# A mixture-of-experts kernel: FFN output buffer two units deep, gathers issued one behind each scatter-add

**Trace summary.** How to read it: one execution, slowest core, us unless ns; L and a number is a source line. 1 busy time by engine, 2 the same in 40 slices (tenths; PEclk the granted TensorE clock), 3 DMA queues, 4 the chain that set the end, 5 groups by cost and what they waited for, 6 DMA issues and landing times. The chain is left out here.

```text
span 644.2 us, 10970 instructions
## 1 busy us (share of the span) xinstructions
PE 529.2 (82%) x3437; PEld 492.0 (76%) x3437; DVE 403.3 (63%) x991; ACT 202.6 (31%) x452; POOL 330.0 (51%) x365
## 2 busy tenths in 40 slices
PE   5976861749999979898899879996998699979970
PEld 3755740429999978898899779985998698979960
DVE  5688799835776575468545764567465856575410
ACT  1245461305343431244123422332332332323200
POOL 6156557025464466346735574546554656555322
PEclk9999785557999989897989898998999799999995
DMA  6245543302223332423242333233323331212221
GB/s 190 96 152 175 166 149 114 109 25 72 72 46 83 54 102 42 91 48 98 43 98 46 98 70 76 51 81 102 52 43 84 104 54 37 46 24 46 27 25 20
DMA packets 40076, 50.10 MB, mean 78 GB/s; under 512 B 4480, under 2 KB 35816, under 8 KB 40048
## 3 DMA queue, kind: packets, MB, share of 16 engines
q0 software_dynamic: 13232, 18.05, 17.2%
q1 hardware_dynamic: 22592, 27.38, 13.2%
q10 hardware_dynamic: 4224, 4.33, 2.0%
HBM read 32.14 MB, written 17.60 MB: 77 GB/s over the span
## 5 line engine op out<-in xcount | busy, mean ns | idle before, releaser
L521 POOL DMA_INDIRECT out_dram<-y_out,unit_token x72 | 116.3, 1615 | 191.6 <-DMA out_dram<-y_out,unit_token 147.4
L622 ACT ACTIVATE h_f<-bank,b1T 128x384 f32<-128x384 f32 (+1 forms) x192 | 107.4, 561 | 305.2 <-PE bank L1172 232.4
L1168 PE MATMUL bank<-in_hi,w_hi 128*128 128x384 f32 (+1 forms) x384 | 133.5, 348 | 42.0 <-ACT h_f L622 41.3
L1188 PE MATMUL bank<-w_hi,h_hi 128*128 128x256 f32 (+1 forms) x576 | 164.7, 286 | 0.5 <-DVE y_sum L976 0.5
L1189 PE MATMUL bank<-w_lo,h_hi 128*128 128x256 f32 (+1 forms) x576 | 162.2, 282 | 0.0
L1190 PE MATMUL bank<-w_hi,h_lo 128*128 128x256 f32 (+1 forms) x576 | 162.0, 281 | 0.0
L1169 PE MATMUL bank<-in_hi,w_lo 128*128 128x384 f32 (+1 forms) x384 | 131.5, 342 | 0.0
L1172 PE MATMUL bank<-in_lo,w_hi 128*128 128x384 f32 (+1 forms) x384 | 131.5, 342 | 0.0
L976 DVE TENSOR_TENSOR y_sum<-bank,b_wide 128x256 f32<-128x256 f32 (+1 forms) x72 | 30.1, 419 | 153.1 <-DMA out_dram<-y_out,unit_token 141.8
L1168 PEld LDWEIGHTS bank<-in_hi,w_hi 128*128 128x128 f32 x384 | 76.4, 199 | 46.0 <-ACT h_f L622 44.7
L1188 PEld LDWEIGHTS bank<-w_hi,h_hi 128*128 128x128 f32 (+1 forms) x576 | 105.6, 183 | 1.2 <-DVE y_sum L976 0.7
(11 more groups left out here) (168 smaller groups left out, 523.8 us busy)
## 6 DMA issues: line engine op xcount, KB each, us to landing
w_raw<-in_L_ffn_W_dram SPq DMA_DIRECT2D x16, 1024.0 KB, 5.4
rows_scratch<-rows ACTq DMA_DIRECT2D x8, 528.0 KB, 3.1
x_sb<-in_x_dram SPq DMA_DIRECT2D x16, 256.0 KB, 2.9
out_dram<-x SPq DMA_DIRECT2D x16, 256.0 KB, 3.0
gathered<-rows_scratch,unit_token POOLq DMA_INDIRECT x72, 2.8
out_dram<-y_out,unit_token POOLq DMA_INDIRECT x72, 3.9
b_wide<-in_L_ffn_b_dram SPq DMA_DIRECT2D x8, 128.0 KB, 3.1
wq_sb<-in_L_xattn_Wq_dram SPq DMA_DIRECT2D x1, 256.0 KB, 3.6
```

Source lines behind the costliest of these rows:

```text
L521: pool.indirect_dma_start(out[:, :], bass.IndirectOffsetOnAxis(ap=unit_token[0:n_rows, u, j:j + 1], axis=0), y_out[0:n_rows, j, :], None, ...
L622: act.activation(h_f32[:, chunk % 3, 0:N], ps_up[chunk % 3][:, 0:N], ACT.Gelu, bias=cols(b1T, HC * e + c, 1)).then_inc(gelu_made, 1)
L1168: pe.matmul(to, w1_hi[par][:, k, cut], hi, start=(k == 0), stop=False)
L1188: pe.matmul(to, hi, w2_hi[par][:, c, :], start=(c == 0), stop=False)
```

**Starting point.**

| what | value |
|---|---|
| measured time, median of 3 runs | 641.57 us (639.41 to 643.0) |
| profiled execution, its span | 644.2 us |
| PE, DVE, ACT, POOL busy, share of the span | 82%, 63%, 31%, 51% |
| turns of units 3 to 23, first and last start | 183.3 and 590.4 us |
| start to start of matmuls without a wait, up and down | 0.175 and 0.12 us |
| gather and scatter-add, median from issue to landing | 2.8 and 3.9 us |
| idle of VectorE before the last unit's y, until the scatter-add before had landed | 11.36 us |
| last scatter-add issued | 637.98 us |

**Computes.**

```python
x = x + xattn(layernorm(x), ctx_768, Wq, bq, Wk, bk, Wv, bv)
xf = layernorm(x).reshape(T, D)                      # T 4096, D 256
gates = softmax(xf @ Wg.T); topw, topi = top_k(gates, 2)
buf = zeros((E, C + 1, D)).at[e_ord, pos].add(xf[tok_ord])[:, :C]
h = gelu(einsum('ecd,edh->ech', buf, W1) + b1)       # H 1024
y = einsum('ech,ehd->ecd', h, W2) + b2
out = x + sum over k of topw[k] * y[the token's slot]  # dropped tokens add nothing
```

**Change tried.**

`y_out` gets a second half, chosen by the unit's parity, and VectorE's y of a unit waits for the scatter-adds of two units before instead of one. On POOL, a step begins with the copy of the indices and the weights' low parts; each gather of the unit three ahead now stands directly behind the scatter-add of the same tile number. The clearing of the spare output rows is cut into four transfers, so that the count starts at 4 (`landed`).

```diff
-        y_out = sb("y_out", [P, UT, D])
+        y_out = sb("y_out", [P, 2, UT, D])
+        def landed(tiles):
+            return 16 * (tiles + CLEARS)
...
+            def take_tokens(it, u):
                 unit = BODY * it + u
+                pool.tensor_copy(unit_token[:, u % BODY], cols(slot_token, UT * unit, UT)).then_inc(unit_token_made, 1)
+            def gather(it, u, j):
+                ring, index, n_rows = u % 3, u % BODY, tile_rows(u, j)
+                if j == 0:
+                    pool.wait_ge(unit_token_made, BODY * it + u + 1)
+                    pool.sem_inc(pool_waits, 1)
+                pool.indirect_dma_start(
+                    gathered[0:n_rows, ring, j, :], None, rows_dram[:, :],
+                    bass.IndirectOffsetOnAxis(ap=unit_token[0:n_rows, index, j:j + 1], axis=0),
+                ).then_inc(rows_in[ring], 16)
...
-                if not last or u + 3 < BODY:
-                    pool.wait_ge(turned, unit + 1)
-                    pool.wait_ge(gate_copied, unit + 1)
-                    gather(it, u + 3)
+                more = not last or u + 3 < BODY
+                if more:
+                    take_tokens(it, u + 3)
                 if not last or u < UE:
                     if u % UE == 0:
                         w1_low(e + 1, par)
...
-                    pool.wait_ge(y_added, 16 * (tile + 1))
+                    pool.wait_ge(y_added, landed(tile))
                     pool.sem_inc(pool_waits, 1)
                     pool.indirect_dma_start(
                         out[:, :], bass.IndirectOffsetOnAxis(ap=unit_token[0:n_rows, u, j:j + 1], axis=0),
-                        y_out[0:n_rows, j, :], None, compute_op=ALU.add,
+                        y_out[0:n_rows, u % 2, j, :], None, compute_op=ALU.add,
                     ).then_inc(y_added, 16)
+                    if more:
+                        if j == 0:
+                            pool.wait_ge(turned, unit + 1)
+                            pool.wait_ge(gate_copied, unit + 1)
+                        gather(it, u + 3, j)
...
-                dve.wait_ge(y_added, 16 * (UT * unit + 1))
+                dve.wait_ge(y_added, landed(UT * (unit - 1)))
```

More of the change, by code:

```diff
@@ L66, in xattn_moe @@
     CHOICES = TOP_K * E
+    CLEARS = 4
     assert KD == 2 and PB == 4 and ST % UT == 0 and UE == 3 and KEYS == 64 and P < CD <= 2 * P and TILES % 2 == 0
@@ L390, in _ @@
             steps_of_part3(sp, step3)
-            sp.wait_ge(y_added, 16 * (UT * UNITS + 1))
+            sp.wait_ge(y_added, landed(UT * UNITS))
         @block.gpsimd
@@ L406, in _ @@
             pool.wait_ge(zeroed, 2)
-            pool.dma_start(out[T:T + P, :], zeros[:, 0:D]).then_inc(y_added, 16)
+            for i in range(CLEARS):
+                part = slice(i * P // CLEARS, (i + 1) * P // CLEARS)
+                pool.dma_start(out[T + i * P // CLEARS:T + (i + 1) * P // CLEARS, :], zeros[part, 0:D]).then_inc(y_added, 16)
             const(pool.affine_select(out=ident[:], in_=ones[:], compare_op=ALU.is_equal, fill=0.0, base=0, pattern=[[-1, P]], channel_multiplier=1))
@@ L475, in _ @@
             w2_low(0, 0)
-            def gather(it, u):
-                ring, index = u % 3, u % BODY
+            def take_tokens(it, u):
                 unit = BODY * it + u
[L482 to L490, removed]
+                pool.tensor_copy(unit_token[:, u % BODY], cols(slot_token, UT * unit, UT)).then_inc(unit_token_made, 1)
[8 more added lines that the diff above has]
+                ).then_inc(rows_in[ring], 16)
             for ring in range(2):
@@ L498, in _ @@
             for u in range(3):
-                gather(0, u)
+                take_tokens(0, u)
+                for j in range(UT):
+                    gather(0, u, j)
             def step3(it, u, last):
@@ L977, in step3 @@
                     dve.wait_ge(y_summed, tile + 2)
-                    dve.tensor_scalar(y_out[0:m, j], y_sum[0:m, j], gate_of[0:m, u % 3, j:j + 1], None, ALU.mult).then_inc(y_ready, 1)
+                    dve.tensor_scalar(y_out[0:m, u % 2, j], y_sum[0:m, j], gate_of[0:m, u % 3, j:j + 1], None, ALU.mult).then_inc(y_ready, 1)
             steps_of_part3(dve, step3)
```

**After the run.** Slower: a run takes 5.2% more time than it did.

The changed kernel takes 675.96 us (median of 4 runs, 672.47 to 677.3) against 641.40 us before: ratio 1.0515, 95% interval 1.0463 to 1.0566, so slower by about 5%. The profiled execution has a span of 674.0 us, 29.8 us more than before.

What follows compares the result with a forecast made beforehand. The prediction took POOL and the scatter-adds, not TensorE, to bound the FFN. Some 2 us less over seven experts and about 6 at the end made 8 us less, scaled to the median 634 us, range 612 to 658.

Steps and rivals of the forecast that it cites:

- What bound the kernel before: In the FFN, POOL and the scatter-adds were claimed to set the pace, not TensorE: 20.4 us a unit against about 18.
- Hiding the gathers in POOL's idle time: On POOL, gathers were to fit into the 3 us idle behind each scatter-add and let y run on time.
- The loop through the gather: From scatter-adds through the third gather, turn, first down tile and y to the next scatter-adds: 19.3 us a unit, 58 an expert.
- the first down tile: TensorE's first tile of the down stage, behind the turn, in the loop: 2.9 us.
- y and the signals: VectorE's y after the first down tile, with the signals, as the loop's last term: 1.1 us.
- Spacings, gather and turn: Loop terms: two scatter-add spacings 9.5 us, the scatter-add's issue and the gather's landing about 4.9, turn 0.9.
- The allowance for low parts and weight loads: Low parts blocking VectorE before y and weight loads slowing a scatter-add: 2 to 3 us an expert, making about 60.7.
- The strongest way to the other side: Low parts put y 3 to 4 us late in two units of three: expert 64 us, kernel 655; slower overall 0.38.
- The end of the kernel: After the last gather, the last expert's y no longer waits for the landing and scatter-adds follow TensorE: about 6 us less.
- The sum: Whole kernel: some 2 us less over seven experts and about 6 us less at the end, together 8 us less.

**Why the prediction was wrong.**

The main cause of the loss: the change put the last gather of a unit behind the third scatter-add of the unit three before. In TensorE's order the turn of that gather stands ahead of the down stage that makes the next unit's y. The scatter-adds of one unit thereby hold up those of the next, in a loop that took 21.6 us a unit where a unit took 20.4 us before. TensorE's wait for gathered rows rose from 8.8 to 70.1 us, and the kernel went from 641.40 to 675.96 us. Further kernels were timed beside the kernel before, which took 647.34 us in those runs. With all three gathers behind the first scatter-add, nothing else altered, the changed kernel took 596.7 us, 7.9% less than the kernel before; with all three behind the third, 748.47 us; with the gathers as in the change but the buffer one unit deep, 676.47 us.

Point by point:

- **What bound the kernel before: right.** The prediction named POOL's sequence with the scatter-adds in it. With the deeper buffer alone y stopped waiting for landings, yet the time fell only 0.6%, because two units of that sequence still took 41.85 us, against 41.95 before.
- **Hiding the gathers in POOL's idle time: right.** From the first scatter-add of a unit to the third it is 9.4 us on average, where 9.5 was assumed. The transfers did not hinder each other either: the medians from issue to landing stayed at 2.8 us for gathers and 3.8 against 3.9 us for scatter-adds.
- **The loop through the gather: seen, but sized too small, and this is the step that failed.** The prediction added up the way from a unit's first scatter-add to the next unit's: two spacings, the last gather, the turn, the first down tile, y and the signals, 19.3 us in all. With its allowance for low parts and weight loads that was 20.2 us, just under the 20.4 us of before. Over the first 21 loops of the profiled execution it measured (629.24 - 175.44) / 21 = 21.6 us. Spacings, gather and turn came out near the forecast (9.4, 5.0 and 1.1 us on average against 9.5, 4.9 and 0.9). Two terms did not:
  - **y and the signals**, from the end of the first down tile to the scatter-add, were priced at 1.1 us and took 2.3 on average. Where nothing else holds VectorE they take 1.94 us (475.16 to 477.10): 0.20 until y_sum starts, 0.46 from there to y_out, 1.28 from there to the scatter-add. The last piece alone is more than the price. The rest of the 2.3 is VectorE's hold of the next point.
  - **The first down tile** was priced at 2.9 us, 0.12 us a matmul, the distance of an unhindered run. But it stands behind TensorE's wait for the gather. It took 3.9 us on average: 2.9 in eight of the 21 loops, and 3.7 to 5.3 in the other 13, in part at the lower of TensorE's two clocks (1.2 instead of 2.4 GHz). In the loop of 455.76 to 477.10 us (21.34 us) it took 4.14: its first twelve matmuls needed 473.73 - 471.02 = 2.71 us instead of 1.44, at a granted clock of 0.57 between 470 and 474 us.
- **The allowance for low parts and weight loads, 2 to 3 us an expert: on the path, but too large.** While POOL makes low parts, an operation of VectorE of 0.55 us takes some 5.8 us (first rows below). In five of the 21 loops, each in another expert, the tile ran at full clock and VectorE's backlog came last: y_sum started 1.8 to 1.9 us after TensorE's tile instead of 0.2, without a wait. That is 0.4 us a loop on average, 1.2 an expert. In a sixth such loop the lower clock made TensorE's tile late, and the hold fell into that time (second rows). The 124.7 us of waits in front of y_sum all end with TensorE, but such a sum leaves out the operations that start without a wait. The long landings of scatter-adds are gone: the longest fell from 6.9 to 4.4 us.
- **The strongest way to the other side, 64 us an expert and 655 us: near by luck.** It rested on low parts that delay y by 3 to 4 us in two units of three. An expert measured 3 x (621.6 - 189.6) / 20 = 64.8 us, against 3 x (590.4 - 183.3) / 20 = 61.1 before, but the hold is 1.2 us of it; the rest lies in the loop's own terms and the clock.
- **The end of the kernel, 6 us less: mis-sized.** From the last turn to the end it was 644.2 - 590.4 = 53.8 us before and 674.0 - 621.6 = 52.4 after, 1.4 less. Of the nine scatter-adds of the last three units, the first is issued at 629.24 and the last at 667.85, 4.8 us apart on average: most of these still wait for each other's landing, so they cannot follow a down tile every 2.9 us. The deeper buffer only removes y's wait beside them.
- **The sum.** Twenty distances of turns at 21.60 instead of 20.36 us make 24.9 us. The first units, before that, add 6.3 us (the fourth turn starts at 189.6 instead of 183.3, and already waits 4.9 us for its gather), and the end gives back 1.4. That is 29.8 us, the whole difference of the spans (674.0 and 644.2). The forecast had 2 us less, nothing and 6 us less in these three places.

The first scatter-adds of the first loop and behind the last one, and the last of the kernel:

```profile
175.44 1.67 POOL L529 DMA_INDIRECT out_dram<-y_out,unit_token  x1 [3.71 <-DVE y_out L992]
...
629.24 1.57 POOL L529 DMA_INDIRECT out_dram<-y_out,unit_token  x1 [10.55 <-DVE y_out L992]
...
667.85 1.45 POOL L529 DMA_INDIRECT out_dram<-y_out,unit_token  x1 [3.08 <-issue]
```

One part of this is read from the rows of one execution and was not isolated by a run: how much of the loop's excess is the lower clock, how much y with its signals and how much VectorE's hold. That TensorE's waits and the lower clock come from the gather's lateness is shown, since with all three gathers behind the first scatter-add the granted clock was 1.00 over 370 us.

VectorE's timeline of the changed kernel while POOL makes low parts (from 230.06 us, for 4.97 us), in a loop where the first down tile ran from 232.62 to 235.55 us at full clock:

```profile
229.59 5.86 DVE L963 TENSOR_TENSOR h_lo<-h_f,h_hi 128x384 fp32r<-128x384 f32 x1
...
237.35 0.15 DVE L954 COPY gate_of<-gathered 128x3 f32 x1
237.42 0.41 DVE L990 TENSOR_TENSOR y_sum<-bank,b_wide 128x256 f32<-128x256 f32 x1
```

The same in a loop where the tile ran at the lower clock (low parts from 424.12 us, for 4.95 us):

```profile
422.57 0.55 DVE L963 TENSOR_TENSOR h_lo<-h_f,h_hi 128x384 fp32r<-128x384 f32 x1
...
423.66 5.83 DVE L963 TENSOR_TENSOR h_lo<-h_f,h_hi 128x384 fp32r<-128x384 f32 x1
...
432.64 0.42 DVE L990 TENSOR_TENSOR y_sum<-bank,b_wide 128x256 f32<-128x256 f32 x1 [1.10 <-PE bank L1204]
```

In the first, y_sum follows VectorE's own work without a gap, 1.87 us after the tile. In the second, the hold ends at 429.49, and y_sum at 432.64 has waited for TensorE (1.10 us).

**What to carry to other kernels.**

Idle time behind a transfer can be filled with another transfer's issue: with one gather behind each scatter-add, the scatter-adds stayed 4.7 us apart. But ask when that other transfer must have landed. Here a unit's last gather moved from ahead of a unit's first scatter-add to 11.2 us behind it, and so became part of a loop through POOL, the DMA, TensorE and VectorE. When an issue is moved, add up the whole way from it back to itself, one unit later, with every hand-over in it, and give engine work behind a new wait a second price at the rate that the engine shows after waits. When a sum of waits shows nothing for an engine, look also for operations that start late without a wait. Of three placings of the gathers in POOL's order, the earliest gave 596.7 us, the middle one 676 and the latest 748.5, while the deeper buffer alone gave 0.6%: the order inside one engine's queue was worth more than the buffer's depth. Whether the early gathers need the deeper buffer was not tried.

**What was not expected of the hardware.**

- After 1.89 us of idle TensorE, in front of the turn at 470.04 us, the granted clock was 0.57 for 4 us, with matmuls 0.21 instead of 0.12 us apart, so that this wait cost more than its own length. Not every such wait does: after 1.92 us, in front of the turn at 231.51 us, the granted clock was 1.00 and the first down tile took 2.9 us (row below, as the windows above). The length of the wait alone does not tell the two apart; what does is not shown here.
- A VectorE operation of 0.55 us took 5.83 us while POOL made four low parts in 4.95 us. The prediction had read this from a tensor_scalar; here it is a tensor_tensor with two operands in SBUF. The Trainium skill, "SBUF — State Buffer", section "SBUF: two separate sides", states that such an operation and a GpSimd operation that reads SBUF exclude each other for the whole instruction; the row agrees, and shows the hold to last over all four of POOL's operations, although by the profile VectorE's operation started 0.46 us before the first of them.

```profile
231.50:236.00 4.50, 4.49 (x34) 4.05 (x35) 4.50 (x3) 0.73 (x2) 3.52 (x3) 1.00 0.01 4
```
